# First causal step scored by halves of the queries, with its row maxima put in place by TensorE and ScalarE, and idle products redistributed

## The chip, the cores and the metric

One core of one Trainium2 chip runs the kernel. The metric is the device time of one launch in microseconds (us). The kernel before takes 618.82 us, the median of three runs (618.5 to 620.5). A TensorE clock of 1.00 in the profile is 2.4 GHz, 0.50 is 1.2 GHz.

## The reference, cut to what matters

The input x is 2 batches of 1024 tokens of 128 numbers. Four residual blocks follow one another: causal attention with 16 heads of 8, a linear layer on values rounded to int8, windowed attention with 16 heads of 64 and 32 picked tokens, and the linear layer again. The change lies in the first block and beside it.

```python
x = x + _L0_attn_a_ref(_layernorm(x, axis=-1), L0_attn_a_W, L0_attn_a_b)
x = x + _L0_ffn_ref(_layernorm(x, axis=-1), L0_ffn_weight_q, L0_ffn_weight_scale, L0_ffn_bias)
x = x + _L0_attn_b_ref(_layernorm(x, axis=-1), ...)
x = x + _L0_ffn_ref(_layernorm(x, axis=-1), L0_ffn_weight_q, L0_ffn_weight_scale, L0_ffn_bias)
# of _L0_attn_a_ref, with H = 16, D = 8:
qkv = jnp.einsum('btc,oc->bto', x, W) + b
att = jnp.einsum('bhtd,bhsd->bhts', q, k) / math.sqrt(D)
att = jnp.where(causal, att, -jnp.inf)
att = jax.nn.softmax(att, axis=-1)
y = jnp.einsum('bhts,bhsd->bhtd', att, v)
```

## The kernel before

**Steps.** The first block runs as eight steps q = 0 to 7, each of four heads of one batch (steps 0 to 3 batch 0, steps 4 to 7 batch 1). Float32 queries and keys are split into three bfloat16 parts (high, middle, low), and all nine products of parts are stacked along the contraction: `qst` and `kst` hold 72 rows (`ROWS`) for each head, in three stacks that the steps use in turn. SyncE loads them, 18 loads a step, from `parts` (batch 1: `parts[1]`); for step 0 alone they come from `partsr`, made ahead of the others.

**Maxima.** For each step TensorE computes the scores with queries down the partitions in 22 units (`maximum`, L1581): the four heads of query tiles 0 and 1, then two heads, then one head of tiles 4 to 7, each of 128 (t + 1) keys. They pass through a ring of two slots of two PSUM banks (banks 0 to 3). VectorE reduces each unit to the negated maximum (`maximum`, L953). When all 22 are done, `split_maxima` splits the 32 columns into three bfloat16 parts, TensorE turns them (`k == NM`, L1600), VectorE copies the turned rows to `nT`, and SyncE loads these into three further rows of `qst` (`load_rows`, L647). `kst` holds ones in these rows, so the score product subtracts the maximum.

**Scores.** `score` computes the scores with keys down the partitions over 75 rows (`MROWS`) in 38 units: 11 for the queries 0 to 511 (c = 0) and 27 for the rest (c = 1). They use PSUM banks 4 to 6. ScalarE takes the exponential (L1399), GpSimd masks the diagonal blocks, `weigh` sums with the values in 12 groups (L1660, float32) into bank 7, and ScalarE copies each half out (L1413). `gather` turns the outcome of a step, VectorE divides, GpSimd adds it to x.

**Order.** Each engine's order is written out ahead of time: every piece of work gets a planned time (`max_time`, `score_time`, `weigh_time`, the tables `FIRST_AT`, `FIRST_F` and others, with 30 planned units for a step), and each engine runs its list sorted by it. An engine does not pass over a piece that waits. The maxima of step q + 1 lie among the scores of step q. The maxima of step 0 lie alone, among the projections of batch 1 (`FIRST_AT`: `hT`, `q`, `k`, `v` and the turned weights `wq`), which ScalarE takes out of PSUM in its own order. Between steps 4 and 7, TensorE and the others also carry the linear layer and the norms of batch 0 and the picking of its 32 tokens (`FIRST_F`, `PICKS_F`). From about 300 us on the windowed attention runs.

**Idle products.** `keep_busy(n)` issues n products of constants, 128x512, whose outcome is not read (L1534). They stand at the start (6), in every unit of maxima of steps 0, 5, 6 and 7 (one each), ahead of the turning of step 0's maxima (6), and ahead of the first score (6).

```python
            if k == NM:
                if q == 0:
                    pe.wait_ge(bank_taken[7], PROJECT_USES[7])
                    keep_busy(6)
...
            if q == 0 or q > GROUPS:
                keep_busy(1, 2 * s)
```

## Time and profile before

| | |
|---|---|
| median of three runs | 618.82 us |
| profiled execution | 622.2 us, of which span 620.5 us |
| mean TensorE clock | 0.974 |
| TensorE / VectorE / ScalarE / GpSimd busy | 580.1 / 444.6 / 406.8 / 240.2 us |
| first reduction of a maximum starts | 24.80 us |
| last reduction of step 0 ends | 54.17 us |
| first exponential starts | 62.68 us |
| turned rows of steps 0 and 1 copied | 55.4 and 89.7 us |
| turned rows of steps 4, 5, 6 and 7 copied | 176.3, 209.8, 245.7 and 283.7 us |

Times in the profile are counted from the start of the span. Matmuls are pipelined, so a product's drawn duration is longer than the time for which it holds the engine. An idle time is followed by what ended it.

### The profile page before, as it was taken

The page shows a single profiled execution, that of the slowest core. Times are in us where ns is not written, and L with a number is a line of the kernel's source. Part 1 is how long each engine was busy: PE and PEld are TensorE (multiplying, and loading weights), DVE is VectorE, ACT ScalarE, POOL GpSimd, SP SyncE. Part 2 cuts the span into 40 slices and gives each one's busy share as a digit, 9 for nine tenths or more (in the row PEclk, how much of TensorE's full clock was granted, in tenths as well). Part 3 has the DMA queues.
Part 4 walks back from the last instruction along what each step waited for, and adds up shares of the span by engine and source line. Part 5 has one row for each costly group of instructions (what it writes and reads, how often), then busy time and mean ns, then how long its engine had stood idle before and what let it go on. Part 6 is the DMA issues. An engine that isn't in the chain of part 4 may idle for free.

```text
span 620.5 us, 13480 instructions
## 1 busy us (share of the span) xinstructions
PE 580.1 (93%) x4906; PEld 358.7 (58%) x4906; DVE 444.6 (72%) x1263; ACT 406.8 (66%) x902; POOL 240.2 (39%) x470
## 2 busy tenths in 40 slices
PE   6898999999999998998998999999999999999974
PEld 3454435444444443432546777777777787778753
DVE  5778578788778987967657868568936757567565
ACT  4853567676766675687565777856657777677752
POOL 2244525132222442505020775964334353362322
PEclk9899699999999999999998999999999999999988
DMA  3340504144404050000000000000000000000000
GB/s 104 88 60 15 72 3 61 20 87 137 69 18 62 8 72 3 3 0 3 2 2 2 2 2 2 2 1 3 2 1 2 1 18 3 1 18 3 1 18 17
DMA packets 14566, 15.29 MB, mean 25 GB/s; under 512 B 2878, under 2 KB 10049, under 8 KB 14501
## 3 DMA queue, kind: packets, MB, share of 16 engines
q1 hardware_dynamic: 13951, 14.17, 12.2%
q8 instruction: 39, 0.64, 0.4%
q10 hardware_dynamic: 550, 0.26, 0.1%
q14 instruction: 26, 0.21, 0.1%
HBM read 3.67 MB, written 1.05 MB: 8 GB/s over the span
## 4 chain that ended last, share of the span: by engine, by line
PE 72%; DVE 12%; ACT 9%; issue 4%; POOL 2%; DMA 1%; POOLq 0%; DVEq 0%; ACTq 0%
PE PS L1660 10%; PE PS L1616 9%; PE PS L1639 9%; PE PS L1770 7%; PE PS L1792 6%; PE PS L1807 5%; PE PS L1839 4%; PE PS L1766 4%; PE PS L1848 4%; DVE neg L953 3%; PE PS L1534 3%; PE PS L1830 2%; ACT pr L1479 2%; PE PS L1619 2%; ACT probs L1399 2%
## 5 line engine op out<-in xcount | busy, mean ns | idle before, releaser
L1399 ACT ACTIVATE probs<-PS 128x512 f32<-128x512 f32 (+1 forms) x304 | 157.9, 578 | 91.9 <-PE PS L1639 90.1
L953 DVE TENSOR_REDUCE neg<-PS 128x1 f32<-128x640 f32 (+7 forms) x176 | 175.4, 1027 | 48.0 <-PE PS L1619 46.4
L743 POOL TENSOR_SCALAR_AFFINE_SELECT probs<-probs 128x128 f32<-128x128 f32 (+2 forms) x176 | 60.5, 350 | 119.0 <-ACT probs L1399 114.8
L1616 PE MATMUL PS<-kst,qst 72*128 72x512 bf16 (+3 forms) x384 | 99.4, 336 | 1.9 <-DVE neg L953 1.8
L1639 PE MATMUL PS<-qst,kst 75*128 75x512 bf16 (+3 forms) x384 | 96.9, 334 | 2.3 <-ACT probs L1399 1.9
L1479 ACT ACTIVATE pr<-pr,nmin 128x160 f32<-128x160 f32 x256 | 87.9, 420 | 3.2 <-DVE nmin L1173 3.1
L1173 DVE CUSTOM_DVE_ANT_0 pr<-PS,masks 128x160 f32<-128x160 f32 x256 | 65.2, 319 | 18.7 <-PE PS L1792 17.8
L1660 PE MATMUL PS<-probs,va 128*9 128x512 f32 (+3 forms) x768 | 75.6, 492 | 2.2 <-ACT oT L1413 1.6
L1185 DVE TENSOR_REDUCE sums<-pr 128x6 f32<-128x960 f32 (+1 forms) x48 | 50.0, 1041 | 36.1 <-ACT pr L1479 35.3
L1458 ACT ACTIVATE pT<-PS 128x512 f32<-128x512 f32 x64 | 36.5, 594 | 36.8 <-PE PS L1807 36.7
L1616 PEld LDWEIGHTS PS<-kst,qst 72*128 72x128 bf16 x384 | 36.4, 100 | 40.5 <-DVE neg L953 12.8
L861 POOL TENSOR_TENSOR pr<-pr,inv 128x768 f32<-128x768 f32 (+1 forms) x42 | 56.4, 1343 | 0.0
L1619 PE MATMUL PS<-causal,identb 128*128 128x128 bf16 x256 | 53.7, 224 | 0.0
L860 POOL TENSOR_TENSOR prg<-pr,inv 128x192 f32<-128x192 f32 (+1 forms) x42 | 20.3, 483 | 85.3 <-DVE inv L1187 85.2
L1639 PEld LDWEIGHTS PS<-qst,kst 75*128 75x128 bf16 x384 | 32.2, 100 | 36.0 <-ACT probs L1399 21.7
L1534 PE MATMUL PS<-causal,identb 128*128 128x512 bf16 x106 | 41.3, 417 | 8.9 <-DVE neg L953 4.9
L1792 PE MATMUL PS<-kT,qT 64*128 64x160 f32 x512 | 48.9, 321 | 0.5 <-DVE vg L1144 0.5
L1792 PEld LDWEIGHTS PS<-kT,qT 64*128 64x128 f32 x512 | 37.2, 190 | 8.8 <-issue 8.2
L1807 PE MATMUL PS<-ident,pr 128*128 128x128 f32 x256 | 38.8, 285 | 1.2 <-ACT xqT L1416 0.7
L1839 PE MATMUL PS<-pT,vw 128*64 128x128 f32 x512 | 38.7, 284 | 0.2 <-ACT pT L1458 0.2
L1619 PEld LDWEIGHTS PS<-causal,identb 128*128 128x128 bf16 x256 | 25.5, 100 | 20.7 <-issue 2.7
L1770 PE MATMUL PS<-hT,wq 128*128 128x128 f32 x256 | 36.9, 287 | 0.3 <-ACT probs L1399 0.3
(219 smaller groups left out, 875.1 us busy)
## 6 DMA issues: line engine op xcount, KB each, us to landing
qst<-parts SPq DMA_DIRECT2D x63, 64.0 KB
kst<-parts SPq DMA_DIRECT2D x63, 64.0 KB
out_dram<-xs SPq DMA_DIRECT2D x3, 256.0 KB, 2.2
qst<-partsr SPq DMA_DIRECT2D x6, 96.0 KB
kst<-partsr SPq DMA_DIRECT2D x6, 96.0 KB
xs<-in_L_attn_a_x_dram SPq DMA_DIRECT2D x2, 256.0 KB, 3.9
xs<-in_L_attn_a_x_dram SPq DMA_DIRECT2D x1, 512.0 KB, 5.7
wk<-in_L_attn_b_w_k_dram SPq DMA_DIRECT2D x1, 512.0 KB, 5.2
```

The costliest lines, as they stand in the source:

```text
L953: dve.tensor_reduce(neg[:, q % 2, h0:h0 + nh, t], src, X, ALU.max, negate=True).then_inc(max_drained, 1)
L1173: ins = dve.tensor_tensor_reduce(pr[par][:, h0 + h], PS[:, slot + h % 2, KEYS * (h // 2):KEYS * (h // 2 + 1)], masks[at[0]][:, at[1]], 1.0 ...
L1399: act.activation(probs[:, at % PROB_SLOTS, 0:nh * wide], PS[:, SCORE_BANK[q, u], 0:nh * wide], ACT.Exp).then_inc(exped, 1)
L1479: ins = act.activation(pr[par][:, h], pr[par][:, h], ACT.Exp, bias=nmin[:, par, h:h + 1], scale=-1.0)
L1616: mm = pe.matmul(PS[:, bank, at:at + ws], qst[i][0:ROWS, h, P * t:P * (t + 1)], kst[i][0:ROWS, h, s0:s0 + ws], start=True, stop=not last_p ...
L1619: mm = pe.matmul(PS[:, bank, at + ws - P:at + ws], identb[:], causal[:], start=False, stop=True)
L1639: mm = pe.matmul(PS[:, bank, n * wide:(n + 1) * wide], kst[i][0:MROWS, h0 + n, P * j:P * (j + 1)], qst[i][0:MROWS, h0 + n, lo_:lo_ + wide] ...
L1660: mm = pe.matmul(PS[32 * h:32 * h + VCOLS, 7, lo_ - BANK * c:BANK], va[:, q // GROUPS, q % GROUPS, j, h], probs[:, s, (h % per) * wide:(h ...
L1770: mm = pe.matmul(bank[:, P * r:P * (r + 1)], (wq if name[0] == "q" else wk)[:, c:c + P], h, start=True, stop=True)
L1792: mm = pe.matmul(PS[:, slot + half, KEYS * k:KEYS * (k + 1)], qT[rows, par, h0 // 2 + k], kT[rows, par, h0 // 2 + k], start=True, stop=True)
L1807: mm = pe.transpose(bank[:, P * r:P * (r + 1)], src, ident[:])
L1839: mm = pe.matmul(out_of(s, g, r), vw[:, s % 2, 4 * g + r], pT[:, 4 * g + r], start=False, stop=True, skip_group_check=True)
```

## The change

- In step 0 the maxima of tiles 0 to 3 are split as soon as they are there (`parts` 0), those of tiles 4 to 7 at the end (`parts` 1). For each half TensorE issues 16 small products that put the three parts straight onto partitions 96 to 98 of PSUM (`first_rows_of`, in a slot of the ring), and ScalarE copies these in two pieces of 1024 into `qst[0]` (`take_first_rows`). Step 0's rows no longer pass through `nT` and SyncE. Its score products take 99 rows, so ScalarE fills rows 64 to 95 of `qst[0]` and `kst[0]` with zeros first (`fill`), and SyncE waits for both fills ahead of the loads of ones, of which there is one more.
- The 11 score units of c = 0 of step 0 lie among the last maxima of step 0, their four weighing groups right behind; `wq` moves to the end of batch 1's projections and the others move up a little.
- The table of the exponential is loaded ahead of batch 1's queries on ScalarE (`trial`).
- VectorE's statistics of batch 1 lie between its pieces of the first split in place of behind them.
- `first_low(1)` on GpSimd is placed in its list, as its two sides, in place of waiting for the fourth `neg_chain`; the additions of the value bias move back by 7 planned units.
- `keep_busy(1)` runs in units 0 to 17 of step 0 and 11 to 21 of steps 5 and 6; one group of six stands ahead of the second half's turning.

```diff
 def score_time(q, u):
+    if q == 0 and u < FIRST_SCORES:
+        return MAX_START + 16.0 + 0.5 * u
     return start_a(q) + STEP_A * SCORE_AT[u]
 
 
 def weigh_time(q, g):
+    if q == 0 and g < HALF:
+        return STEP_START - 4.5 + 1.5 * g
     return start_a(q) + STEP_A * WEIGH_AT[g]
...
-FIRST_AT = [("v", (0, 0), 2.0), ("v", (0, 1), 3.5), ("wq", 0, 5.0), ("hT", (1, 0), 5.6), ("hT", (1, 1), 6.6), ("q", (1, 0), 8.0),
-            ("q", (1, 1), 9.5), ("k", (1, 0), 11.0), ("k", (1, 1), 12.5), ("v", (1, 0), 14.0), ("v", (1, 1), 15.5)]
+FIRST_AT = [("v", (0, 0), 2.0), ("v", (0, 1), 3.5), ("hT", (1, 0), 5.0), ("hT", (1, 1), 6.0), ("q", (1, 0), 7.2),
+            ("q", (1, 1), 9.3), ("k", (1, 0), 10.6), ("k", (1, 1), 11.9), ("v", (1, 0), 13.2), ("v", (1, 1), 14.5), ("wq", 0, 15.3)]
...
+    items += [(max_time(0, FIRST_HALF + 4) - 0.05, "a", "half", (0, 0)), (max_time(0, NM), "a", "half", (0, 1))]
...
-        items.append((max_time(q, NM - 1) + 0.65, "a", "parts", (q, 0)))
-        items.append((max_time(q, NM) + 0.6, "a", "rows", (q, 0)))
+        items.append((max_time(q, NM - 1) + 0.65, "a", "parts", (q, 1)))
+        if q > 0:
+            items.append((max_time(q, NM) + 0.6, "a", "rows", (q, 0)))
         items.append((gather_time(q) + 0.6, "a", "divide", (q, 0)))
-    items.append((STEP_START + 2.0, "a", "zero", (0, 0)))
+    items.append((max_time(0, FIRST_HALF - 1) + 0.65, "a", "parts", (0, 0)))
+    items.append((max_time(0, NM) + 0.3, "a", "zero", (0, 0)))
...
-    items += [(STEP_START + 5.0 + 6.0 * k + 3.0 * i, "a", "bias", (i, k)) for i in range(BATCH) for k in range(4)]
+    items += [(STEP_START + 9.0 + 7.0 * side, "a", "low", (side,)) for side in range(2)]
+    items += [(STEP_START + 12.0 + 6.0 * k + 3.0 * i, "a", "bias", (i, k)) for i in range(BATCH) for k in range(4)]
...
             sp.wait_ge(onesb_made, 1)
+            sp.wait_ge(first_filled, 2)
             for i in range(STACKS):
                 sp.dma_start(kst[i][ROWS:MROWS], over(onesb[:, None], [PARTS, QUAD, SEQ])).then_inc(k_ones_in, 16)
+            sp.dma_start(kst[0][FIRST_ROW:FIRST_ROW + PARTS], over(onesb[:, None], [PARTS, QUAD, SEQ])).then_inc(k_ones_in, 16)
...
             load(1)
-            load_rows(0)
             load(2)
...
-            pool.wait_ge(neg_chain, 4)
-            first_low(1)
...
+            def second_stats(ts):
+                chain(*[dve.bn_stats(raw[:, t], xs[:, 1, t]) for t in ts])
+
             dve.wait_ge(x_in[2], 16)
-            chain(*[dve.bn_stats(raw[:, t], xs[:, 1, t]) for t in range(HALF)])
+            second_stats(range(2))
             dve.wait_ge(bcolr_copied, 2)
             for k in range(2):
                 cols = slice(BANK * k, BANK * (k + 1))
                 dve.wait_ge(rep_ready, 2 * k + 1)
                 dve.tensor_scalar(qkr[:, 0, cols], PS[0:COPIES, 4 + 2 * k, :], float(HD_A) ** -0.5, bcolr[:, 0:1],
                                   ALU.mult, ALU.add).then_inc(rep_full[0], 1)
-                for side in (k, 1 - k):
-                    rep_rests(side, k)
+                if k == 0:
+                    second_stats(range(2, 5))
+                else:
+                    chain(*[dve.bn_aggr(mv[:, 1, t], raw[:, t]) for t in range(TILES)])
+                    dve.tensor_scalar(root_t[:, 1], mv[:, 1, :, 1], 1e-5, None, ALU.add).then_inc(varied, 1)
+                rep_rests(k, k)
+                if k == 0:
+                    second_stats(range(5, TILES))
+                rep_rests(1 - k, k)
                 for side in (k, 1 - k):
                     rep_lows(side, k)
-            chain(*[dve.bn_stats(raw[:, t], xs[:, 1, t]) for t in range(HALF, TILES)])
-            chain(*[dve.bn_aggr(mv[:, 1, t], raw[:, t]) for t in range(TILES)])
-            dve.tensor_scalar(root_t[:, 1], mv[:, 1, :, 1], 1e-5, None, ALU.add).then_inc(varied, 1)
...
+            def split_maxima(q, half):
+
+                if q == 0:
+                    cut = slice(HALF * half, HALF * (half + 1))
+                    highest, np_, left_over = neg[:, 0, :, cut], nfirst[:, half], nrestf[:, half]
+                    dve.wait_ge(max_drained, COUNT["max", (0, NM - 1 if half else FIRST_HALF - 1)] + 1)
+                else:
+                    highest, np_, left_over = neg[:, q % 2], nparts[:, q % 2], nrest[:]
+                    dve.wait_ge(max_drained, COUNT["max", (q, NM - 1)] + 1)
+                base = 4 * (q + half)
+                dve.tensor_copy(np_[:, 0], highest).then_inc(neg_chain, 1)
...
+            def fill(stack):
+                act.activation(stack[64:FIRST_ROW].rearrange("p h s -> p (h s)").bitcast(F32).rearrange("p (a b) -> p a b", b=P),
+                               over(ident[64:FIRST_ROW, None], [FIRST_ROW - 64, QUAD * SEQ // 2 // P, P]), ACT.Copy, scale=0.0).then_inc(first_filled, 1)
...
+            def take_first_rows(half):
+                r = RING["half", (0, half)]
+                act.wait_ge(first_turned_rows, half + 1)
+                for two in range(2):
+                    act.activation(qst[0][FIRST_ROW:FIRST_ROW + PARTS, 2 * two:2 * two + 2, BANK * half:BANK * (half + 1)],
+                                   PS[FIRST_ROW:FIRST_ROW + PARTS, 2 * (r % 2) + two, :].bitcast(BF16).rearrange("p (h s) -> p h s", h=2),
+                                   ACT.Copy).then_inc(first_rows, 1)
...
+            fill(qst[0])
             first_root_of(1, 0, slice(HALF, TILES))
             first_turned(0, 0)
+            fill(kst[0])
             first_weights()
             act.wait_ge(bcolr_copied, 2)
             rep_high(0, 0)
...
                 if i == 1:
+                    for k in range(2):
+                        first_turned(1, k)
+                    take_first_rows(0)
                     act.wait_ge(w64_in, 16)
                     act.activation(wbf[:], w64[:, :, 0], ACT.Copy).then_inc(w_cast, 1)
-                    act.activation(wqT[:], ready(act, ("wq",))[:, 0:P // 2].bitcast(BF16), ACT.Copy).then_inc(taken_by(("wq",)), 1)
-                    for k in range(2):
-                        first_turned(1, k)
+                    act.activation(trial[:], ident[0:1, 0:1], ACT.Exp)
...
+                    elif before[0] == "half":
+                        pe.wait_ge(first_rows, 2 * before[1][1] + 2)
...
+            def first_rows_of(half):
+
+
+                r = RING["half", (0, half)]
+                turn_free(r)
+                if half:
+                    keep_busy(6, 2 * (r % 2))
+                pe.wait_ge(neg_chain, 4 * half + 4)
+                for h in range(QUAD):
+                    for t in range(HALF):
+                        mm = pe.transpose(PS[FIRST_ROW:FIRST_ROW + PARTS, 2 * (r % 2) + h // 2, 0:BANK].bitcast(BF16)[:, BANK * (h % 2) + P * t:BANK * (h % 2) + P * (t + 1)],
+                                          nfirst[:, half, :, h, t], identb[:])
+                mm.then_inc(first_turned_rows, 1)
...
-                    if q == 0:
-                        pe.wait_ge(bank_taken[7], PROJECT_USES[7])
-                        keep_busy(6)
-                    pe.wait_ge(neg_chain, q * 4 + 4)
+                    pe.wait_ge(neg_chain, q * 4 + 8)
...
-                if q == 0 or q > GROUPS:
+                if q == 0 and k < NM - QUAD or GROUPS < q < STEPS_A - 1 and k >= NM // 2:
                     keep_busy(1, 2 * s)
...
+                rows = MROWS if q > 0 else FIRST_ROW + PARTS
                 before = unit_before(q, u)
                 if (q, u) == (0, 0):
-                    pe.wait_ge(k_ones_in, 16 * STACKS)
-                if (q, u) == (0, 0):
-                    keep_busy(6).then_inc(kept_busy, 1)
-                if u == 0:
-                    pe.wait_ge(rows_loaded[q % 2], 48 * (q // 2 + 1))
+                    pe.wait_ge(k_ones_in, 16 * (STACKS + 1))
+                if q == 0 and u in (0, FIRST_SCORES):
+                    pe.wait_ge(first_rows, 2 if u == 0 else 4)
+                if q > 0 and u == 0:
+                    pe.wait_ge(rows_loaded[q % 2], 48 * (q // 2 + q % 2))
```

## Rows read from the trace of the kernel before

**Rows 1.** The page: busy times, granted clock in 40 slices, two of the groups (x: count).

```profile
PE 580.1 (93%) x4906; PEld 358.7 (58%) x4906; DVE 444.6 (72%) x1263; ACT 406.8 (66%) x902; POOL 240.2 (39%) x470
...
PEclk9899699999999999999998999999999999999988
...
L953 DVE TENSOR_REDUCE neg<-PS 128x1 f32<-128x640 f32 (+7 forms) x176 | 175.4, 1027 | 48.0 <-PE PS L1619 46.4
...
L1534 PE MATMUL PS<-causal,identb 128*128 128x512 bf16 x106 | 41.3, 417 | 8.9 <-DVE neg L953 4.9
```

**Rows 2.** Busy time by stretches: us, busy (x instructions) by engine, clock, DMA.

```profile
55.40:89.70 34.30, 32.05 (x191) 13.16 (x189) 23.81 (x29) 16.21 (x32) 13.40 (x24) 0.80 0.29 40
147.60:176.30 28.70, 28.41 (x234) 12.75 (x232) 23.31 (x29) 20.04 (x41) 8.24 (x23) 1.00 0.28 43
176.30:209.80 33.50, 33.50 (x265) 15.69 (x264) 27.80 (x49) 21.50 (x42) 9.94 (x32) 1.00 0.25 37
209.80:245.70 35.90, 34.12 (x264) 14.99 (x262) 30.74 (x55) 24.52 (x50) 13.73 (x35) 1.00 0.24 35
245.70:283.70 38.00, 36.75 (x268) 16.23 (x268) 28.30 (x53) 27.14 (x57) 12.28 (x38) 1.00 0.01 2
```

**Rows 3.** The chain that ended last, from 230 to 312: start, us, what.

```profile
231.78 0.22 PE PS L1534
...
272.52 1.23 DVE neg L953
```

**Rows 4.** VectorE in order of time: start, us, work, [idle before, releaser].

```profile
24.80 1.81 DVE L953 TENSOR_REDUCE neg<-PS 128x4 f32<-128x512 f32 x2
...
49.55 4.62 DVE L953 TENSOR_REDUCE neg<-PS 128x1 f32<-128x1024 f32 x4 [0.22 <-PE PS L1619]
...
55.88 3.65 DVE L953 TENSOR_REDUCE neg<-PS 128x4 f32<-128x512 f32 x4 [0.25 <-PE PS L1619]
```

**Rows 5.** TensorE in order of time, 55 to 120.

```profile
59.50 2.77 PE L1534 MATMUL PS<-causal,identb 128*128 128x512 bf16 x6
62.06 0.58 PE L1639 MATMUL PS<-qst,kst 75*128 75x512 bf16 x1
...
81.16 1.05 PE L1660 MATMUL PS<-probs,va 128*9 128x512 f32 x8 [0.23 <-ACT oT L1413]
```

**Rows 6.** Busy time by four stretches, for the clock.

```profile
25.00:26.00 1.00, 0.46 (x2) 0.19 (x3) 1.00 (x2) 1.00 (x4) 0.00 (x0) 0.50 0.41 136
50.00:59.00 9.00, 6.44 (x44) 2.96 (x42) 8.26 (x13) 1.94 (x3) 3.87 (x4) 1.00 0.02 4
59.00:62.00 3.00, 3.00 (x10) 1.13 (x9) 1.75 (x2) 0.00 (x0) 0.62 (x1) 0.51 0.22 68
66.00:76.00 10.00, 10.00 (x42) 4.47 (x41) 5.30 (x7) 4.87 (x10) 6.92 (x14) 0.50 0.59 74
```

**Rows 7.** ScalarE in order of time, 0 to 80.

```profile
9.17 0.58 ACT L1321 ACTIVATE ahT<-PS 128x512 f32<-128x512 f32 x1
...
12.82 0.63 ACT L1300 ACTIVATE partsr<-qkr 96x512 bf16<-96x512 f32 x1 [2.44 <-DVE qkr L928]
...
32.70 0.79 ACT L1347 ACTIVATE va<-PS 128x128 f32<-128x128 f32 x4 [1.75 <-PE PS L1553]
...
34.39 0.33 ACT L1369 ACTIVATE wbf<-w 128x128 bf16<-128x128 int32 x1
...
50.68 1.28 ACT L1399 ACT_TABLE_LOAD   x1
62.68 0.60 ACT L1399 ACTIVATE probs<-PS 128x512 f32<-128x512 f32 x1 [10.72 <-PE PS L1639]
```

**Rows 8.** SyncE's queue in order of time, 0 to 90.

```profile
3.61 2.44 SPq L628 DMA_DIRECT2D kst<-onesb  x3
13.47 0.83 SPq L655 DMA_DIRECT2D qst<-partsr  x1
...
55.65 2.95 SPq L647 DMA_DIRECT2D qst<-nT  x3
```

More of the change, by code:

```diff
@@ L26 @@
 MROWS = ROWS + PARTS
+FIRST_ROW = 96
 COPIES = PARTS * QUAD * HD_A
@@ L62 @@
 PROB_SLOTS = NU // 2
+FIRST_HALF = [t for t, *_ in MAX_UNITS].index(TILES // 2)
+FIRST_SCORES = [PROB_GROUPS[g][0] for g, *_ in PROB_UNITS].index(1)
 STEP_A, STEP_B = 30.0, 16.5
@@ L246, in pe_order @@
     for q in range(STEPS_A):
-        items += [(max_time(q, k), "a", "max", (q, k)) for k in range(NM + 1)]
+        items += [(max_time(q, k), "a", "max", (q, k)) for k in range(NM + 1 if q else NM)]
         items += [(score_time(q, u), "a", "score", (q, u)) for u in range(NU)]
@@ L273, in act_order @@
         items += [(copy_time(q, c), "a", "copy", (q, c)) for c in range(2)]
+    items.append((max_time(0, NM) + 0.5, "a", "half", (0, 1)))
     items.append((start_b(STEPS_B - 1) + 2.0, "g", "try", NL - 1))
@@ L303 @@
         COUNT[_name, _at] = len(COUNT)
+        RING[_name, _at] = len(RING_KEYS)
+        RING_KEYS.append((_name, _at))
+    elif _name == "half":
         RING[_name, _at] = len(RING_KEYS)
@@ L455, in build @@
         nT = mem.new("nT", [QUAD * PARTS * TILES, 2, P], BF16)
+        nfirst = mem.new("nfirst", [P, 2, PARTS, QUAD, HALF], BF16)
+        nrestf = mem.new("nrestf", [P, 2, QUAD, HALF], F32)
         ainv = mem.new("ainv", [P, TILES, QUAD], F32)
@@ L708, in first_rest, with first_low @@
                                            ALU.subtract).then_inc(rest_made[i][side], 1)
-            def first_low(i):
-                for side in range(2):
+            def first_low(i, sides=range(2)):
+                for side in sides:
                     for k in range(2):
@@ L866, in _ @@
                     mask(*at)
+                elif name == "low":
+                    first_low(1, at)
                 elif name == "own":
@@ L953, in maximum @@
                 dve.tensor_reduce(neg[:, q % 2, h0:h0 + nh, t], src, X, ALU.max, negate=True).then_inc(max_drained, 1)
-            def split_maxima(q):
-                dve.wait_ge(max_drained, COUNT["max", (q, NM - 1)] + 1)
-                np_ = nparts[:, q % 2]
-                dve.tensor_copy(np_[:, 0], neg[:, q % 2]).then_inc(neg_chain, 1)
-                dve.wait_ge(neg_chain, q * 4 + 1)
-                dve.tensor_tensor(nrest[:], neg[:, q % 2], np_[:, 0], ALU.subtract).then_inc(neg_chain, 1)
-                dve.wait_ge(neg_chain, q * 4 + 2)
-                dve.tensor_copy(np_[:, 1], nrest[:]).then_inc(neg_chain, 1)
-                dve.wait_ge(neg_chain, q * 4 + 3)
-                dve.tensor_tensor(np_[:, 2], nrest[:], np_[:, 1], ALU.subtract).then_inc(neg_chain, 1)
+            def split_maxima(q, half):
[8 more added lines that the diff above has]
+                dve.tensor_copy(np_[:, 0], highest).then_inc(neg_chain, 1)
+                dve.wait_ge(neg_chain, base + 1)
+                dve.tensor_tensor(left_over, highest, np_[:, 0], ALU.subtract).then_inc(neg_chain, 1)
+                dve.wait_ge(neg_chain, base + 2)
+                dve.tensor_copy(np_[:, 1], left_over).then_inc(neg_chain, 1)
+                dve.wait_ge(neg_chain, base + 3)
+                dve.tensor_tensor(np_[:, 2], left_over, np_[:, 1], ALU.subtract).then_inc(neg_chain, 1)
             def copy_rows(q):
@@ L970, in copy_rows @@
                 dve.wait_ge(max_scored, COUNT["max", (q, NM)] + 1)
-                if q >= 2:
-                    dve.wait_ge(rows_loaded[q % 2], 48 * (q // 2))
+                if q > 2:
+                    dve.wait_ge(rows_loaded[q % 2], 48 * (q // 2 - (1 - q % 2)))
                 dve.tensor_copy(nT[:, q % 2], PS[0:96, 2 * (r % 2), 0:P // 2].bitcast(BF16)).then_inc(max_drained, 1)
@@ L1246, in _ @@
                 elif name == "parts":
-                    split_maxima(at[0])
+                    split_maxima(*at)
                 elif name == "rows":
@@ L1390, in _ @@
                             first_values(i, k)
+                if i == 1:
+                    act.activation(wqT[:], ready(act, ("wq",))[:, 0:P // 2].bitcast(BF16), ACT.Copy).then_inc(taken_by(("wq",)), 1)
             def exponential(q, u):
@@ L1489, in _ @@
             for what, name, at in ACT_ORDER:
-                if what == "a":
+                if name == "half":
+                    take_first_rows(1)
+                elif what == "a":
                     (exponential if name == "exp" else copy_out)(*at)
@@ L1638, in score @@
                 for n in range(nh):
-                    mm = pe.matmul(PS[:, bank, n * wide:(n + 1) * wide], kst[i][0:MROWS, h0 + n, P * j:P * (j + 1)],
-                                   qst[i][0:MROWS, h0 + n, lo_:lo_ + wide], start=True, stop=True)
+                    mm = pe.matmul(PS[:, bank, n * wide:(n + 1) * wide], kst[i][0:rows, h0 + n, P * j:P * (j + 1)],
+                                   qst[i][0:rows, h0 + n, lo_:lo_ + wide], start=True, stop=True)
                 mm.then_inc(scored, 1)
@@ L1886, in _ @@
                     maximum(*at)
+                elif name == "half":
+                    first_rows_of(at[1])
                 elif name == "score":
```

8 lines of the change are left out of this document (4 added, 4 removed).

## Prediction

> **What bounds the kernel now.** I read the page first, for what is busy and how often the idle products occur; then busy time by stretches cut at the copies of the turned maxima; then each engine's instructions from 0 to 90 us; last the chain of waits. TensorE is busy for 93% of the span and its clock row dips twice in the first eighth, while 106 idle products take 41.3 us as drawn [rows 1]. "Drawn" overstates them: one ends about 0.17 us after the next has begun. On the chain an idle product at full clock holds the path for 0.22 us (0.217 in the groups), and that is my price for one [rows 3].
>
> The stretches show three regimes [rows 2]. Step 147.6 to 176.3, with no idle product, takes 28.7 us with TensorE busy for 28.41 of it: TensorE's own length. The next takes 33.5 us, busy throughout. The difference, 4.8 us, is 22 idle products at 0.217: on a full TensorE they cost what they weigh. The two after it (35.9 and 38.0 us) have some TensorE idle time, 1.8 and 1.25 us, and more on the others: VectorE 30.7 and 28.3 us, ScalarE 27.1 us in the last. The first step, 55.4 to 89.7, takes 34.3 us for the work of a 29 us step, at a mean clock of 0.80.
>
> Why the first step is long can be read in order. VectorE ends the last maximum of step 0 at 54.17 and starts the first of step 1 at 55.88 [rows 4]; between them it splits the maxima in 0.85 us and copies the turned rows. SyncE needs 2.95 us to issue the three loads of the rows from 55.65 on, and they land after that [rows 8]. TensorE fills with six idle products from 59.50 on, which run at half clock (2.77 us as drawn), and the first score comes at 62.06 [rows 5]; ScalarE has idled 10.7 us [rows 7]. The clock is then at half from 66 to 76 [rows 6], after a stretch with short waits; TensorE was 0.72 busy from 50 to 59. A similar spell is on at 25 us: VectorE comes to its first maximum at 24.80, and TensorE has waited for it [rows 4, 6].
>
> **The change, part by part.**
>
> *Idle products.* `keep_busy(1)` now runs for step 0 in units 0 to 17, and for steps 5 and 6 in units 11 to 21: 18 + 22 in place of 22 + 66. The two groups of six beside the first rows and first score become one. So 44 fewer beside the second batch:
> - step 5's maxima (176.3 to 209.8): 11 x 0.217 = 2.4 us, TensorE busy throughout, so all of it counts: -2.4. VectorE's 27.8 us in 31.1 leaves it room.
> - step 6's (209.8 to 245.7): 2.4 us on offer. VectorE's 30.7 us would fill 92% of 33.5, and TensorE waits for it already, so I take two thirds: -1.6 (bounds 0 and -2.4).
> - step 7's (245.7 to 283.7): 22 x 0.217 = 4.8 us. TensorE would have 32.0 us of work, VectorE 28.3, ScalarE 27.1, and the chain there runs through VectorE's maxima as well [rows 2, 3]. I take a little over half: -2.6 (bounds 0 and -4.8). The top-k on VectorE behind it is released by this same work, so it starts earlier by about as much.
>
> *The two fills.* Each is 32 partitions by 2048 elements, a shape with no row. The nearest is the 128x512 copy at 9.17: 0.58 us drawn, the next one starting 0.49 later [rows 7]. Four of them give 2.0 to 2.3 us; I take 2.2. By the Trainium skill ("ScalarE: Activation LUTs", What ACT_TABLE_LOAD costs), an activation with immediate scale and bias takes 186 ns and 0.833 ns an element, which would be an estimate of 1.9 us; no row here has this width. The first fill stands ahead of the second root and the first `ahT` copy, which starts at 9.17 now: both move by 1.6 us, and with them the first projections, `qkr` and the parts. The second fill lies in ScalarE's idle time before the first high part (2.44 us, ending at 12.82) together with `first_weights`, and is hidden. Without that cover it would cost its 2.2 us.
>
> *SyncE.* It now waits for both fills (about 13.5) and issues four loads of ones, 0.81 us each by the three at 3.61: free at 16.7. The first load of parts was issued at 13.47 and could now go at 15.0, so it waits 1.7 us more [rows 8]. The queue then issues back to back, and its sixth load, issued by 21.7, lands near 23.5. That costs nothing of its own, since VectorE is later still (next).
>
> *VectorE's moments of the second batch.* About 2.3 us of them leave the place before the first maximum and go into gaps. But VectorE still waits for ScalarE's third root there, and ScalarE reaches it after both fills' shift, at about 24.7. Reciprocal and shift take 0.8: first maximum near 25.6, where it is 24.80 now. So +0.8, not -2.3.
>
> *Batch 1 products among the maxima.* `wqT` no longer holds TensorE before `hT` (ScalarE's cast is at 34.39). Instead `q` of batch 1 waits for `first_turned(1, .)`, which ScalarE reaches at 33.5 to 34.0 (it now ends batch 0 at 34.39; 0.8 comes on top, and the 1.75 us wait at 32.70 goes for the most part [rows 7]). Units 6 and 7 are by then reduced, where unit 6 begins at about 36 now. Then the half turn takes a slot of the ring of two, and ScalarE's two copies of 1024 elements (1.0 to 1.2 us each, twice a 512 copy) hold the slot: unit 11 waits for them, about 1.2 us of VectorE idle. The exponential's table load (1.28 us, at 50.68 in idle time now [rows 7]) moves ahead of batch 1's queries. These cancel: I put the last reduction of step 0 at 54.7, +0.5, with 11 of the 38 scores and their exponentials already done.
>
> *After it.* Splitting 0.9, sixteen small transposes 1.0, then the first four weighs: the first group, 4 x 512 columns, takes 1.05 us drawn at full clock and holds TensorE for 0.98, so all four with 1280/512 as many take 2.4 us [rows 5], then the first unit of step 1's maxima: VectorE starts it near 59.5 (TensorE's own part of it 0.5), where it is 55.88 now (+3.6). No score follows until unit 11 (its place is 8 us into the step by the planner's times), so VectorE sets the pace for units 0 to 10: 8448 of the 18432 columns of a step whose reductions take 175.4/8 = 21.9 us [rows 1], so 10.1 us, until 69.8. From unit 12 to the turned rows a full step takes 15.1 us (0.527 x 28.7); the four weighs, 2.4, are gone: 12.7. Next rows at 82.8 in place of 89.7: -6.9. From this goes the clock: TensorE has some 5 us of work in the 10 us in which VectorE paces. I allow one spell like that of 66 to 76, whose half beside the VectorE-bound part costs nothing and whose other 5 us cost 2.5, and 1.2 for spells earlier, in 33 to 40: -3.2 (bounds +1, if those last, and -6.9).
>
> Less is saved if a run of the kernel before has shorter spells than the profiled one. The first low masks on GpSimd, `first_low(1)`, take 4.5 us and run in its idle time after the early masks.
>
> **Sum.** -3.2 - 2.4 - 1.6 - 2.6 = -9.8. The profiled execution took 622.2 us (span 620.5, and 1.7 around it), 3.4 us above the median of 618.8; that surplus may well be low clock in just these steps, so I give back 1.3: -8.5 from the median, **610.3 us**.
>
> **Rivals.**
>
> *A, only one half pays.* Either ScalarE is the bound of the start (4.2 us of fills and 4.4 of row copies ahead of batch 1) and the first step gives 0, leaving -6.6: 612.2; or the first step gives -3.2 and of the second batch only the TensorE-bound stretch pays, 2.4: 613.2. For it: ScalarE is fully busy in the second at 25 [rows 6], and the waits after 235. Against it: ScalarE idles 10.7 us before its first exponential. About 613.
>
> *B, the clock falls beside the second batch: slower.* The dip at 59 came behind a stretch in which TensorE was 0.72 busy with short waits [rows 6]. With 4.8 us out of a stretch of 38.0 that idles 1.25 already, the share busy would be 32.0 of 38.0 if nothing else shortened; in its opening, where batch norm statistics sit among the maxima, lower. A spell at half clock costs half its length where TensorE binds. It decides when low clock in 176 to 300 exceeds 2 x 8.5 = 17 us. With 30 us of it: 618.8 - 8.5 + 15 = 625. Against it: steps 1 to 3 have no idle products, are 99% busy and stay at 1.00. By the Trainium skill ("TensorE: Matmul & The Clock Gate", A second HAM failure mode: psum-queue depth-cycling), TensorE that idles briefly between groups while cycling through PSUM can swing between both clock levels; this trace agrees in step 0 and not in steps 1 to 3.
>
> *C, no change.* The new waits of the first step cost 2 to 3 us (the ring's slot, the late start at 59.5, a low clock through 33 to 45) and just the TensorE-bound 2.4 us comes back: 618 to 619. The start was priced at +0.5 against +4 or more for this.
>
> **How the numbers follow.** 0.3% is 1.9 us, about what a measurement of this kernel can tell from no change. Forecast (606 to 612) 0.50; A 0.24; better than the forecast (all bounds, -16.4 at most) 0.06; C 0.08; B 0.12. Faster 0.80, within 0.3% 0.08, slower 0.12. The range reaches from 603, short of all bounds together, to 619, over A and C: about 0.85. The forecast's own range is 606 to 613.
>
> **What would show it.** Right: copies of the turned rows 31 us apart for step 5, 34 for step 6 and 34 to 36 for step 7, clock 1.00 throughout; first maximum at 25 to 26; last of step 0 at 54 to 55; first exponential near 50; next rows at 83 to 87. Wrong: clock rows below 1.00 between 176 and 300 (B); a last maximum of step 0 after 57, or VectorE idle over 5 us in 55 to 70 (A or C); stretches of 35 to 38 us with TensorE idle in steps 6 and 7 (A).

## The result, and the profile after

The changed kernel takes 624.97 us, the median of 20 runs (618.07 to 628.22); the kernel before, in the same sessions, 619.38 (614.66 to 622.55, 20 runs). The ratio is 1.008, its 95% interval 1.0056 to 1.0104: 0.8% slower, where 1.4% faster was forecast. Such a ratio leaves out the few runs that fell in a slower state and is not the quotient of the two medians, from which it differs here by up to 0.3%.

The two profiled executions do not show this difference: 622.31 us after, 622.2 before. The one of the kernel before is close to the slowest of its 20 runs, that of the changed kernel lies below its median. They do show where time was lost and won. A run also records its mean granted clock. The changed kernel's three runs at 0.979 or more took 618.1 to 619.8 us; its two at 0.955 took 627.1 and 627.2. The clock does not order them fully: three at 0.963 took 628.0 to 628.2. Over its 20 runs the median clock is 0.967, over the 29 runs of the kernel before beside experiments 1 to 4 it is 0.979.

The page of the changed kernel (busy times, and the clock in 40 slices of 15.5 us, against [rows 1]):

```profile
PE 573.3 (92%) x4883; PEld 354.8 (57%) x4883; DVE 448.5 (72%) x1266; ACT 413.6 (67%) x909; POOL 240.3 (39%) x470
...
PEclk9989779999999999899998999999999999999988
```

The clock row now dips to 7 in two slices, 62 to 93 us, and to 8 at about 260. Busy times by the stretches between copies of the turned rows, the first from the end of the last split (us, busy of TensorE, weight loads, VectorE, ScalarE, GpSimd, then clock, DMA; against [rows 2]):

```profile
59.10:92.60 33.50, 31.18 (x183) 12.45 (x184) 23.65 (x27) 12.92 (x23) 7.32 (x10) 0.75 0.06 7
151.00:179.70 28.70, 28.41 (x236) 12.85 (x234) 23.30 (x30) 20.17 (x41) 8.24 (x23) 1.00 0.27 44
179.70:211.00 31.30, 31.30 (x254) 14.31 (x251) 27.54 (x49) 21.00 (x42) 9.91 (x32) 1.00 0.27 40
211.00:246.70 35.70, 32.60 (x252) 13.91 (x252) 30.46 (x55) 24.41 (x50) 13.71 (x35) 1.00 0.24 35
246.70:283.90 37.20, 34.40 (x246) 14.91 (x246) 28.20 (x53) 26.63 (x57) 12.28 (x38) 0.95 0.01 2
```

Step 5 takes 31.3 us (33.5 before), step 6 35.7 (35.9), step 7 37.2 (38.0): 3.2 us back of the 9.5 on offer. From there to the end both kernels take the same 337 us. The loss, 3.4 us by the turned rows of step 3 (at 151.0 in place of 147.6), is ahead of all that. VectorE in order of time, against [rows 4]:

```profile
24.88 2.82 DVE L982 TENSOR_REDUCE neg<-PS 128x4 f32<-128x512 f32 x3
...
31.85 0.74 DVE L994 CAST nfirst<-neg 128x16 bf16<-128x16 f32 x1
32.62 1.08 DVE L996 TENSOR_TENSOR nrestf<-neg,nfirst 128x16 f32<-128x16 f32 x1
33.73 1.07 DVE L998 CAST nfirst<-nrestf 128x16 bf16<-128x16 f32 x1
34.84 1.08 DVE L1000 TENSOR_TENSOR nfirst<-nrestf,nfirst 128x16 bf16<-128x16 f32 x1
35.84 3.19 DVE L982 TENSOR_REDUCE neg<-PS 128x1 f32<-128x640 f32 x4
41.54 0.96 DVE L982 TENSOR_REDUCE neg<-PS 128x1 f32<-128x768 f32 x1 [2.52 <-PE PS L1686]
...
54.52 2.36 DVE L982 TENSOR_REDUCE neg<-PS 128x1 f32<-128x1024 f32 x2 [0.19 <-PE PS L1686]
...
57.97 1.08 DVE L1000 TENSOR_TENSOR nfirst<-nrestf,nfirst 128x16 bf16<-128x16 f32 x1
...
62.71 6.67 DVE L982 TENSOR_REDUCE neg<-PS 128x4 f32<-128x512 f32 x7 [3.06 <-PE PS L1686]
...
92.63 0.22 DVE L1008 COPY nT<-PS 96x128 bf16<-96x128 bf16 x1 [0.41 <-PE PS L1667]
```

The first maximum starts at 24.88, as before. Then the split of the first half, at 31.85, takes four instructions of 0.74, 1.08, 1.07 and 1.08 us, 4.1 in all, for 16 columns; the four of 32 columns took 0.85 us in the kernel before. The last of the second split takes 1.08 as well. The last maximum ends at 56.9 (54.17 before), and the next starts at 62.71, after 3.06 us of waiting. GpSimd at the same two places:

```profile
31.39 4.49 POOL L739 TENSOR_TENSOR parts<-rest,parts 128x512 bf16<-128x512 f32 x4
...
57.88 2.26 POOL L739 TENSOR_TENSOR parts<-rest,parts 128x512 bf16<-128x512 f32 x2
```

It makes the low parts, subtractions with both inputs in SBUF: four from 31.39 to 35.88, one after another, and two from 57.88. In the kernel before, the low parts of batch 0 were made beside no split, and those of batch 1 waited for it. VectorE's four instructions end within 0.1 us of the ends of GpSimd's four. ScalarE, against [rows 7]:

```profile
8.54 1.91 ACT L1312 ACTIVATE qst<-ident 32x2048 f32<-32x2048 f32 x1
...
10.59 0.58 ACT L1368 ACTIVATE ahT<-PS 128x512 f32<-128x512 f32 x1
11.19 1.91 ACT L1312 ACTIVATE kst<-ident 32x2048 f32<-32x2048 f32 x1
...
32.85 1.09 ACT L1368 ACTIVATE ahT<-PS 128x512 f32<-128x512 f32 x2
40.25 1.93 ACT L1362 ACTIVATE qst<-PS 3x1024 bf16<-3x1024 bf16 x2 [6.31 <-PE PS L1648]
...
42.54 1.28 ACT L1422 ACT_TABLE_LOAD   x1
...
60.20 1.93 ACT L1362 ACTIVATE qst<-PS 3x1024 bf16<-3x1024 bf16 x2 [3.02 <-PE PS L1648]
...
73.58 1.09 ACT L1451 ACTIVATE probs<-PS 128x512 f32<-128x512 f32 x2 [6.24 <-PE PS L1707]
```

The fills take 1.91 us each. ScalarE waits 6.31 us, until 40.25, for the first turned half, with batch 1's queries behind it in its list; the table load of 1.28 us follows. The first c = 1 exponential comes at 73.58. The clock by stretches, against [rows 6]:

```profile
64.00:66.00 2.00, 1.16 (x9) 0.54 (x8) 2.00 (x3) 0.00 (x0) 1.11 (x2) 1.00 0.00 0
68.00:70.00 2.00, 1.37 (x8) 0.56 (x6) 1.82 (x3) 0.00 (x0) 0.00 (x0) 0.69 0.00 0
70.00:84.00 14.00, 13.73 (x49) 5.08 (x46) 10.15 (x11) 6.14 (x11) 0.00 (x0) 0.50 0.00 1
84.00:86.00 2.00, 2.00 (x9) 0.64 (x6) 0.35 (x1) 0.00 (x0) 0.00 (x0) 0.55 0.00 0
260.00:265.00 5.00, 5.00 (x29) 2.91 (x27) 3.73 (x6) 2.35 (x5) 4.02 (x14) 0.67 0.01 3
```

In 64 to 66 TensorE is 0.58 busy. From about 69 to 85.8 us it runs at half clock, 17 us, of which it is busy throughout for the last 12. The turned rows of step 1 come at 92.63, where they came at 89.7.

### The profile page after: what moved, and what is told of

It reads as the page before. It is cut to its first block, busy times and chain, and to the rows that moved or that the text cites. A ratio compares the mean times of both kernels' runs of the same rounds, so it can differ in the third digit from the quotient of the medians.

```text
span 620.6 us, 13442 instructions
## 1 busy us (share of the span) xinstructions
PE 573.3 (92%) x4883; PEld 354.8 (57%) x4883; DVE 448.5 (72%) x1266; ACT 413.6 (67%) x909; POOL 240.3 (39%) x470
## 4 chain that ended last, share of the span: by engine, by line
PE 66%; DVE 15%; ACT 11%; issue 4%; POOL 2%; SPq 1%; DMA 1%; POOLq 0%; DVEq 0%; ACTq 0%
PE PS L1728 9%; PE PS L1683 8%; PE PS L1707 8%; PE PS L1838 7%; PE PS L1860 6%; DVE neg L982 5%; PE PS L1875 5%; PE PS L1907 4%; PE PS L1834 4%; PE PS L1916 4%; ACT pr L1531 2%; PE PS L1898 2%; ACT probs L1451 2%; PE PS L1686 2%; PE PS L1590 2%
## 5 line engine op out<-in xcount | busy, mean ns | idle before, releaser
L1683 PE MATMUL PS<-kst,qst 72*128 72x512 bf16 (+3 forms) x384 | 100.9, 342 | 5.1 <-DVE neg L982 3.4
L1707 PE MATMUL PS<-qst,kst 75*128 75x512 bf16 (+7 forms) x384 | 98.4, 337 | 3.1 <-ACT probs L1451 2.0
L1207 DVE CUSTOM_DVE_ANT_0 pr<-PS,masks 128x160 f32<-128x160 f32 x256 | 65.2, 319 | 18.7 <-PE PS L1860 18.2
L1683 PEld LDWEIGHTS PS<-kst,qst 72*128 72x128 bf16 x384 | 35.0, 100 | 48.1 <-DVE neg L982 21.5
L1707 PEld LDWEIGHTS PS<-qst,kst 75*128 75x128 bf16 (+1 forms) x384 | 32.4, 100 | 39.0 <-ACT probs L1451 22.9
L1916 PEld LDWEIGHTS PS<-wo,boT 128*128 128x128 f32 x256 | 30.9, 192 | 9.7 <-issue 6.2
```

What stands on the lines that cost most here:

```text
L1207: ins = dve.tensor_tensor_reduce(pr[par][:, h0 + h], PS[:, slot + h % 2, KEYS * (h // 2):KEYS * (h // 2 + 1)], masks[at[0]][:, at[1]], 1.0 ...
L1683: mm = pe.matmul(PS[:, bank, at:at + ws], qst[i][0:ROWS, h, P * t:P * (t + 1)], kst[i][0:ROWS, h, s0:s0 + ws], start=True, stop=not last_p ...
L1707: mm = pe.matmul(PS[:, bank, n * wide:(n + 1) * wide], kst[i][0:rows, h0 + n, P * j:P * (j + 1)], qst[i][0:rows, h0 + n, lo_:lo_ + wide], ...
```

## Experiments

Every ratio is to the kernel before, run on the same chip in the same session, with its 95% interval. Two theories stood against each other: **the start loses and the second batch pays** (theory 1: the split is held up by GpSimd, and the stretch in which VectorE sets the pace brings the clock down), or **the missing idle products let the clock fall beside the second batch** (theory 2).

**1. The second batch's rule alone, on the kernel before.**

```diff
-                if q == 0 or q > GROUPS:
+                if q == 0 or GROUPS < q < STEPS_A - 1 and k >= NM // 2:
```

> The kernel before, with the new rule for idle products in steps 5 to 7 alone (44 fewer); everything else as before. Theory 1 (the start is what costs, the second batch pays): step 5 becomes 31.4 us long, steps 6 and 7 give 0.3 and 0.8 us, so 2 to 4 us faster than before, about 616. Theory 2 (fewer idle products let the clock fall beside the second batch): low clock between 200 and 290 us in its profile, and 3 to 6 us slower than before.

615.49 us, 0.9964 (0.9936 to 0.9993). Steps 5, 6 and 7 take 31.4, 35.6 and 37.2 us. The clock does fall once, to 0.89 over 250 to 265 us, and yet the kernel is faster, as theory 1 has it.

**2. The changed start alone**, with the kernel before's 66 idle products in steps 5 to 7.

```diff
-                if q == 0 and k < NM - QUAD or GROUPS < q < STEPS_A - 1 and k >= NM // 2:
+                if q == 0 and k < NM - QUAD or q > GROUPS:
```

> The changed kernel with all 66 idle products of steps 5 to 7 back; the changed start stays. Theory 1: slower than the changed kernel by 3 us, so about 8 us slower than before (627 to 629). Theory 2: back to the time before or faster, 617 to 620.

626.13 us, 1.0135 (1.0089 to 1.018). The start alone makes the kernel 1.35% slower; with experiment 1 this refutes theory 2 as the cause. Its clock over 66 to 92 us is 0.61.

**3. GpSimd quiet during the splits**, on the changed kernel.

```diff
             first_rest(0)
+            pool.wait_ge(neg_chain, 4)
             first_low(0)
...
                 elif name == "low":
+                    pool.wait_ge(neg_chain, 8)
                     first_low(1, at)
```

> The changed kernel, but GpSimd makes its low parts of batch 0 only after the first half's maxima are split, and those of batch 1 only after the second half's. Theory 1 with the shared port: the four split instructions take 0.85 us in all in place of 4.1 and 2.1, the second batch of maxima of step 0 (query tiles 4 and on) starts at 32.8 in place of 35.8, the last ends 2 to 3 us earlier (54 in place of 56.9), 2 to 4 us faster than the changed kernel. Rival (the split is slow by itself, at 16 columns in strided form): no difference in the four instructions and none in the time.

619.54 us, 1.0044 (1.0009 to 1.0078), where the changed kernel has 1.008 (1.0056 to 1.0104): the intervals overlap, and the ratios alone do not prove this gain. The trace does. VectorE in order of time:

```profile
33.75 0.17 DVE L996 CAST nfirst<-neg 128x16 bf16<-128x16 f32 x1
33.96 0.18 DVE L998 TENSOR_TENSOR nrestf<-neg,nfirst 128x16 f32<-128x16 f32 x1
34.17 0.18 DVE L1000 CAST nfirst<-nrestf 128x16 bf16<-128x16 f32 x1
34.38 0.18 DVE L1002 TENSOR_TENSOR nfirst<-nrestf,nfirst 128x16 bf16<-128x16 f32 x1
34.48 3.19 DVE L984 TENSOR_REDUCE neg<-PS 128x1 f32<-128x640 f32 x4
...
52.32 2.36 DVE L984 TENSOR_REDUCE neg<-PS 128x1 f32<-128x1024 f32 x2 [0.18 <-PE PS L1688]
...
55.77 0.17 DVE L1002 TENSOR_TENSOR nfirst<-nrestf,nfirst 128x16 bf16<-128x16 f32 x1
...
59.60 0.69 DVE L984 TENSOR_REDUCE neg<-PS 128x4 f32<-128x512 f32 x1 [3.07 <-PE PS L1688]
```

The same four instructions take 0.17 to 0.18 us each, 0.8 from first to last: their length was GpSimd's. Unit 6 starts with the last of them, 0.8 us behind unit 5, where it was 4.0; the last maximum ends at 54.7 in place of 56.9. The first maximum starts anywhere from 24.9 to 26.9 us in the profiled executions of this start, so the time from it to the end of the last is the better measure: 32.0, 32.2 and 31.4 us in the changed kernel and experiments 2 and 4, 29.5 us here and 29.4 in experiment 5. Experiments 4 and 5, alike in their waits for TensorE, put GpSimd's part at 2.0 us; in the other two a longer wait before unit 10 comes on top (2.5 and 2.1 us, elsewhere 1.1). By the Trainium skill ("SBUF — State Buffer", Who interferes with whom) VectorE and GpSimd share a pair of SBUF ports under an exclusive lock, and an instruction of VectorE with both inputs in SBUF contends with GpSimd's reads. The trace agrees for the two subtractions: 1.08 us each beside GpSimd's, 0.18 without, while VectorE's reductions, which read PSUM, keep their 0.96 to 1.23 us beside the same GpSimd work. The two casts have one input each and were stretched as well (0.74 and 1.07 us in place of 0.17 and 0.18). The clock still falls here (0.50 over 64 to 84).

**4. An idle product in each of the first 11 units of step 1**, on the changed kernel.

```diff
-                if q == 0 and k < NM - QUAD or GROUPS < q < STEPS_A - 1 and k >= NM // 2:
+                if q == 1 and k < NM // 2 or q == 0 and k < NM - QUAD or GROUPS < q < STEPS_A - 1 and k >= NM // 2:
```

> The changed kernel with one idle product in each of the first 11 units of step 1's maxima, where VectorE sets the pace. Theory 1: the half-clock spell of 68.6 to 85.8 us goes or shrinks to under 5 us, the turned rows of step 1 come 4 to 7 us earlier (86 to 88 in place of 92.6), 3 to 6 us faster than the changed kernel. Rival (TensorE is late there for its order, not its clock): the 11 products cost up to 2.4 us and the rows come no earlier.

616.94 us, 0.9982 (0.995 to 1.0015): 1.0% below the changed kernel by the ratios, 6 us. VectorE and then the clock by stretches:

```profile
58.28 0.29 DVE L994 CAST nfirst<-neg 128x16 bf16<-128x16 f32 x1
...
65.20 16.34 DVE L982 TENSOR_REDUCE neg<-PS 128x4 f32<-128x1024 f32 x17 [0.20 <-PE PS L1686]
...
88.86 0.22 DVE L1008 COPY nT<-PS 96x128 bf16<-96x128 bf16 x1 [0.41 <-PE PS L1667]
```

```profile
64.00:68.00 4.00, 3.37 (x28) 1.88 (x26) 3.43 (x4) 0.00 (x0) 2.48 (x4) 1.00 0.07 7
68.00:76.00 8.00, 6.97 (x46) 2.82 (x44) 7.82 (x10) 1.68 (x4) 0.00 (x0) 1.00 0.01 2
76.00:88.00 12.00, 11.83 (x75) 3.95 (x74) 11.04 (x13) 8.37 (x16) 1.12 (x3) 1.00 0.00 0
```

The clock stays at 1.00. VectorE reduces 17 units without a pause from 65.2 on, and the turned rows come 30.6 us after the last maximum of step 0 in place of 35.7. They come at 88.9, not at the 86 to 88 expected, since the last maximum ends 1.4 us later in this execution, whose start is that of the changed kernel. The products hold TensorE for 2.4 us (11 at 0.217) in a stretch in which it would idle.

**5. Both repairs together**: the edits of 3 and 4.

> GpSimd's low parts behind the splits and one idle product in each of the first 11 units of step 1, together, on the changed kernel. If the port and the clock are two separate losses their gains add: 5.4 and 8 us off the changed kernel's 625, so 612 to 615, last maximum of step 0 at 54.7, rows of step 1 at 84 to 87, no half-clock spell from 60 to 90. If both were one loss (a late start that brings the clock down): the same as one of them, 617.

611.88 us, 0.9898 (0.9848 to 0.9948). By the ratios this is 1.8% below the changed kernel, where 3 and 4 alone gave 0.4% and 1.0%: two separate losses, whose gains add at the least, as far as ratios known to 0.3 to 0.5% can tell. The interval lies just clear of that of experiment 4 (0.995 to 1.0015), so GpSimd's quiet shows in the time as well. VectorE at the last split, the next maximum and the copy of the turned rows:

```profile
55.44 0.29 DVE L996 CAST nfirst<-neg 128x16 bf16<-128x16 f32 x1
...
60.55 0.69 DVE L984 TENSOR_REDUCE neg<-PS 128x4 f32<-128x512 f32 x1 [3.28 <-PE PS L1688]
...
85.11 0.22 DVE L1010 COPY nT<-PS 96x128 bf16<-96x128 bf16 x1 [0.41 <-PE PS L1669]
```

Last maximum to turned rows: 29.7 us. Experiment 3, the same kernel but for the 11 idle products, took 37.2 us for this (rows at 91.9), with the clock at half from about 64 to 87. Step 7 takes 35.7 us here, clock 1.00 over 210 to 285: without the spell at 260, 22 missing idle products give 2.3 us back.

**6. The first half's weighings among step 1's maxima**, on both repairs.

```diff
-        return STEP_START - 4.5 + 1.5 * g
+        return STEP_START + 1.0 + 2.0 * g
```

> As the kernel with both repairs, but the four weighings of the first half lie among step 1's first maxima (planned times 48, 50, 52, 54) in place of ahead of them. VectorE's idle time before step 1's first maximum is 3.1 to 3.3 us, of which the weighings are some 2.4. If it decides: idle 1 us or less there, 2 us faster than with the two repairs. Rival (TensorE's work is merely moved, the step is bound by TensorE from then on): same time.

612.27 us, 0.9901 (0.987 to 0.9931): nothing. VectorE's wait before step 1's first maximum fell from 3.28 to 1.35 us, and 1.60 us came back behind it as a wait before the second unit. Last maximum to turned rows takes 29.9 us (29.7). The rival holds.

**7. The fills on GpSimd**, on both repairs.

```diff
-            fill(qst[0])
...
-            fill(kst[0])
...
+            pool.wait_ge(strip_made, 3)
+            for n, stack in enumerate((qst[0], kst[0])):
+                if n:
+                    pool.wait_ge(first_filled, 1)
+                pool.memset(stack[64:FIRST_ROW].rearrange("p h s -> p (h s)").bitcast(F32), 0.0).then_inc(first_filled, 1)
+            pool.wait_ge(first_filled, 2)
```

> As the kernel with both repairs, but GpSimd makes the two fills in its idle time before 20 us. ScalarE's second root and first copy come back to 9.1, first maximum of step 0 1.0 to 1.5 us earlier, 1 to 1.5 us faster. Rival: GpSimd's writes hold up VectorE's normalisation or take longer than ScalarE's, so that SyncE's loads start later: same or slower.

611.35 us, 0.9899 (0.9862 to 0.9935): no difference from 5 that can be told. GpSimd's fills, and VectorE's two normalisations of the same shape, in order of time:

```profile
4.46 1.80 POOL L727 MEMSET qst<- 32x2048 f32 x1
6.32 1.80 POOL L727 MEMSET kst<- 32x2048 f32 x1
```

```profile
6.77 2.00 DVE L933 TENSOR_SCALAR xn<-xs,mv,rstd 128x128 f32<-128x128 f32 x4
...
10.65 1.11 DVE L933 TENSOR_SCALAR xn<-xs,mv,rstd 128x128 f32<-128x128 f32 x4
```

The fills take GpSimd 1.80 us each, and the four normalisations beside the second take 2.00 us in place of 1.11. ScalarE is free of them, but the second reciprocal of VectorE starts at 10.44, where it was 9.86 in experiment 5 and 10.71 in the changed kernel: what ScalarE gained, VectorE lost.

**8. Idle products in step 1 on the old start**, that of experiment 1.

```diff
-                if q == 0 or GROUPS < q < STEPS_A - 1 and k >= NM // 2:
+                if q == 0 or q == 1 and k < NM // 2 or GROUPS < q < STEPS_A - 1 and k >= NM // 2:
```

> The kernel before with the new rule for steps 5 to 7 and one idle product in each of the first 11 units of step 1; its start is otherwise the old one, with the rows of the maxima loaded by SyncE. If what the new start needs is only the steady clock, the old one gains by it as well: half-clock time in 59 to 90 shrinks from 13 us, 2 to 4 us faster than the kernel before with the new rule alone (612 to 613). Rival (there TensorE is the bound with its scores still to come, so the products cost what they save): 615 to 617.

612.36 us, 0.992 (0.9887 to 0.9952), against 0.9964 (0.9936 to 0.9993) without them. VectorE's last split of step 0 and the turned rows of step 1:

```profile
55.33 0.18 DVE L959 CAST nparts<-neg 128x32 bf16<-128x32 f32 x1
...
86.07 0.22 DVE L973 COPY nT<-PS 96x128 bf16<-96x128 bf16 x1 [0.41 <-PE PS L1600]
```

The clock over 55 to 86 us is 1.00. From the last maximum to the turned rows the old start takes 30.8 us here, 32.4 in experiment 1 and 35.5 in the profile of the kernel before: the steady clock helps either start. Between this and experiment 5 (0.9898) the intervals overlap. What is left for the halves themselves is 1.4 us by the ratios and 0.5 by the medians of the same session, and the runs can't tell it from zero. No run has the old start with the steady clock and no idle products in steps 5 to 7; whether it would equal experiment 11 is open.

**9. Step 7's idle products back**, on both repairs.

```diff
-                ... or GROUPS < q < STEPS_A - 1 and k >= NM // 2:
+                ... or GROUPS < q < STEPS_A - 1 and k >= NM // 2 or q == STEPS_A - 1:
```

> The kernel with both repairs, with the 22 idle products of step 7's maxima back. The kernel with both repairs has step 7 at 35.7 us and the kernel before at 38.0. If the idle products there weigh half of what they take up: step 7 at 38.0 again, 2 to 2.5 us slower than with both repairs (614), clock 1.00 there. Rival (they pay for themselves by avoiding half-clock spells like the one at 260 us in the changed kernel): same time or faster on the median.

614.03 us, 0.9931 (0.9903 to 0.9959), 2.0 us above experiment 5 by the ratios; step 7 takes 38.0 us at clock 1.00. They cost half of the 4.8 us that they hold TensorE.

**10. The first half turned four units later**, ScalarE's copies of it behind batch 1's keys, on both repairs.

```diff
-    items += [(max_time(0, FIRST_HALF + 4) - 0.05, "a", "half", (0, 0)), ...]
+    items += [(max_time(0, FIRST_HALF + 8) - 0.05, "a", "half", (0, 0)), ...]
...
-                    take_first_rows(0)
...
                 for k in range(2):
                     first_keys(i, k)
+                if i == 1:
+                    take_first_rows(0)
```

> The kernel with both repairs, with the turning of the first half four units later and ScalarE's copies of it behind batch 1's queries and keys, so that ScalarE, idle for 3.6 us before these copies, takes the queries out first. If ScalarE's order holds up batch 1: last maximum of step 0 1 to 2 us earlier, 1 to 2 us faster than with both repairs. Rival (VectorE, with 17.7 us of reductions after unit 5, is the bound once the port is free): last maximum at the same time, same result.

612.94 us, 0.9909 (0.9873 to 0.9944): nothing. ScalarE's wait before the copies, 3.6 us, is gone, but it waits 1.9, 0.39 and 0.83 us for the products of batch 1, and VectorE 1.7 and 1.0 us for TensorE behind them; the last maximum ends 29.6 us after the first starts, where it took 29.4.

**11. No idle products at all in steps 5 to 7**, on both repairs.

```diff
-                if q == 1 and k < NM // 2 or q == 0 and k < NM - QUAD or GROUPS < q < STEPS_A - 1 and k >= NM // 2:
+                if q == 1 and k < NM // 2 or q == 0 and k < NM - QUAD:
```

> The kernel with both repairs, without any idle product in steps 5 to 7 (22 fewer). Step 5, where TensorE is busy throughout, gets shorter by 2.4 us, to 29.0; step 6 by 0.5 or less; 2 to 3 us faster (609) if the clock holds. Rival (the clock falls in 176 to 285 without them): half-clock time there and the same time or slower.

609.61 us, 0.9857 (0.9819 to 0.9895). Steps 5, 6 and 7 by stretches:

```profile
171.50:201.40 29.90, 29.22 (x241) 13.05 (x238) 27.15 (x50) 20.81 (x42) 10.09 (x33) 1.00 0.28 41
201.40:235.60 34.20, 30.33 (x240) 12.75 (x240) 29.67 (x54) 24.06 (x49) 13.53 (x34) 1.00 0.25 37
235.60:271.40 35.80, 32.96 (x246) 13.82 (x246) 28.04 (x53) 26.57 (x57) 12.34 (x38) 1.00 0.01 2
```

30.0, 34.3 and 35.7 us by the copies, at clock 1.00. Against experiment 5, step 5 gave 1.4 more, not 2.4 (TensorE now idles 0.7 of it), and step 6 1.3. Against experiment 9, in the same session, the 44 products are worth 4.4 us, and the intervals do not meet.

**12. All of it**: the edits of 3, 4, 7 and 11.

> Both repairs, the fills on GpSimd, and no idle products in steps 5 to 7. If the gains add: 1.2% and 0.4% below the version with both repairs where these were worth 2.3 and 0.5 us, so 608 to 609.5 us and a ratio near 0.983. Rival (the fills' earlier start is lost again while ScalarE waits for the turned half): the same as without the fills on GpSimd, 609.6.

609.62 us, 0.9855 (0.9815 to 0.9895). The fills on GpSimd add nothing to 11 that can be told. Both beat the kernel before and the changed one.

## Why the prediction was wrong

*The path up to the last maximum of step 0, put at 54.7:* it came at 56.9. Much was as predicted: fills of 1.91 us (2.2), the second root and first `ahT` copy moved by 1.4 (1.6), the sixth load issued by 21.4 (21.7), batch 1's copies of `hT` at 32.85 (33.5), units 6 and 7 reduced ahead of the wait for them, 3.06 us of idle before step 1's first maximum (the weighs), the first exponential at 51.9 (near 50). The first maximum started at 24.88, not 25.6. What failed is a term that was not there: the split of the first half was priced at nothing and that of the second at 0.9, from the kernel before. There, GpSimd waited for the split (`neg_chain` at 4) ahead of its low parts of batch 1. The change takes this wait away, and puts a split beside the low parts of batch 0, which no wait had to hold off. I named those of batch 1 (`first_low(1)`) as running in idle time, did not name those of batch 0, and did not ask what either would hold up. Experiment 3 shows it: from first maximum to last, 29.1 us in the sum, the changed start took 31.4 to 32.2 us, and 29.4 to 29.5 with GpSimd quiet. That the last maximum then ended at 54.7, to the digit, is luck, as the start moves by up to 2 us between executions. By the ratios the loss is 0.4 to 0.8% (1.008 to 1.0044 without the steady clock, 0.9982 to 0.9898 with it).

The wait of 1.2 us put at unit 11 came at unit 10 and took 2.5 us, 1.1 to 2.1 in experiments 2 to 5; in this one the clock was 0.75 over 36 to 40, a spell that the sum had allowed 1.2 us for.

*The first step, -3.2, with one half-clock spell of 10 us that costs 2.5:* this is the term that decides. The rows came 3.0 us later in place of 3.2 earlier, 6 of the 10 us by which the sum of -9.8 missed the profiled execution (the idle products are 3.4). The mechanism was named (TensorE at half its load while VectorE paces, so the clock falls) and mis-sized. The spell lasted 17 us, and its last 12, from 74, lay where TensorE was busy throughout. Last maximum to turned rows took 35.7 us, where the sum had 28.1 at full clock and 30.6 with it.

Experiment 4 measures both parts. At full clock it takes 30.6, so the sum was 2.5 us too short: half of this lies before step 1's first maximum (6.1 us where 4.8 was forecast, the stretched split in it), half behind it (24.6 where 23.3 was forecast), where VectorE paces well past unit 10. The clock cost 5.1 us of the profiled execution, twice the allowance, 7.5 between experiments 3 and 5, and 1.0%, 6 us, by the ratios.

The sum has a slip as well: 59.5, 10.1 and 12.7 make 82.3, not 82.8. And the -6.9 it starts from was taken against a step of the kernel before whose clock was 0.80 over 34.3 us, some 14 us of half clock. Experiment 8 shows 4.7 us to be had on the old start by a steady clock alone (30.8 in place of 35.5 from last maximum to turned rows), which the prediction counted as earned by the new order of the scores.

*The idle products, -2.4, -1.6 and -2.6:* -2.2, -0.2 and -0.8. The one on a full TensorE was right. In step 6 I took two thirds of the offer, but the first 11 units, whose products went, gave next to nothing; those of the other 11 gave 1.3 us when they went too (experiment 11). In step 7 the clock fell once, at 260, and took 1.5 us, where clock 1.00 throughout was forecast; without the spell it gives -2.3 (experiment 5), near the -2.6.

*The rivals:* A had its mechanism of a small return beside the second batch right, but the first step did not give 0; it lost. B forecast the right sign and, with 625, the very time, by luck: it put the low clock beside the second batch, and experiment 1 shows the fewer idle products to be a gain there even with their spell. C was right that the new waits of the first step cost more than they give, and its 618 to 619 left out most of the low clock. The low clock after a stretch of short waits was in its own sentence, under B, with the trace's evidence for step 0; it should have been the first step's main term.
